# Third convolution of a graph network: ScalarE's side pieces trade places with its copies of the sums, and row loads wait for half a buffer

## The chip, the cores and the metric

The kernel runs on one core of a Trainium2 chip. The metric is the device time of one launch in microseconds (us), the median of several runs.

## The reference

Two graph layers over 12,500 nodes of 32 features and 200,000 edges. The first layer is a chain of three spline convolutions. For each edge the position of the edge in a 5x5x5 grid gives eight weights (a product of three piecewise linear functions), the source row is multiplied by the matrices of the eight grid points, and the results are summed over the edges of a node:

```
def spline_conv(x, row, col, basis, idx, W, b):
    z = jnp.einsum('ni,kio->nko', x, W).reshape(N * K, Fout)
    gathered = z[col[:, None] * K + idx]
    msg = jnp.einsum('es,eso->eo', basis, gathered)
    out = jax.ops.segment_sum(msg, row, num_segments=N)
    return out / jnp.maximum(deg, 1.0)[:, None] + b
...
h = jax.nn.elu(spline_conv(ones, row, col, basis, idx, stn1_w, stn1_b))
h = jax.nn.elu(spline_conv(h, row, col, basis, idx, stn2_w, stn2_b))
h = jax.nn.elu(h @ stn3_w + stn3_b)
t = h @ stn4_w + stn4_b
new_pseudo = jnp.clip(pseudo + t[col] - t[row], 0.0, 1.0)
basis2, idx2 = spline_basis(new_pseudo)
return spline_conv(x, row, col, basis2, idx2, conv_w, conv_b)
```

The second convolution has 64 features in and out, the third has 32. The second layer is an attention layer with a gated update. Only the second and third convolutions run the code that is changed.

## The kernel before

Edges are ranked by the node that sums them, so that the rows of an edge lie in device memory in the order of that node. A convolution is one program block with five engines in loops over 98 blocks of 128 nodes (`NB`). Each block has two halves (q is 0 or 1), and each half has 16 windows of 4 nodes. A window is a run of 128 rows that starts at a prefix sum.

- GpSimd gathers the feature rows of all edges, 128 at a time (L942, 1568 gathers), and stores four gathers at a time into `rows` (L949). It follows no other engine; the loads follow it through the semaphore `done`.
- SyncE (SP) issues the loads of the windows from `rows` into `rin`: for each half it waits until the same half of the block before has been spread (L996), and then issues 16 loads, with one read of 8 offsets into registers (L998) ahead of each 8 (L1003). In the third convolution one broadcast load `trow` ends the half (L1007). `rin` has one buffer for each half.
- VectorE makes, for each half: the difference to the node number (L1089), the match `mark` (L1069), the edge's moved position `pos` (L1102 to L1119), eight pieces of `spread` (L1061, feature times match, one for every two windows), the piecewise linear functions `hat` (L1123), `plane` (L1074) and `basis` in two parts (L1079). Six of the eight spreads come ahead of `hat`. Ahead of the half it waits for its loads and for TensorE to have finished the same half of the block before (L1089). Ahead of `hat` it waits for ScalarE's side pieces.
- ScalarE makes the side pieces in six instructions from `pos` (`make_sides`, L655 to L660), copies the sums from PSUM, eight copies for each half (`take_sums`, L1273), and at the block's end copies the mixed result (`take_block`, L1283, L1286).
- TensorE multiplies `basis` by `spread` for 16 windows of a half (L1187) into four PSUM banks of two windows each, so it runs at most four banks ahead of the copies. When both halves are copied it mixes them with the weights (L1201), and then needs ScalarE's L1283 before its last product (L1209), after which the next block begins.

Each engine runs its instructions in the order in which they are written. In the second convolution `make_sides` does nothing, since its functions come with the row.

Of the kernel before, what the change touches and what calls it, by code (L numbers as in the profile page):

```python
# [16 lines left out]
NB = -(-N // P)  # L17
# [41 lines left out]
def bc(ap, shape):  # L59
    return ap.to_broadcast(shape)  # L60
# [591 lines left out]
def hat_sides(act, c, pos, hat, sides, bend, bent, count, ready):  # L652

    for j, knot, scale in ((0, 0, -4.0), (4, 1, 4.0)):
        act.activation(hat[:, :, :, j], pos, ACT.Relu, bias=c.knots[:, knot:knot + 1], scale=scale)  # L655
    for k, knot, scale in ((0, 2, -4.0), (1, 3, 4.0)):
        act.activation(sides[:, :, :, k], pos, ACT.Relu, bias=c.knots[:, knot:knot + 1], scale=scale)
    act.activation(bend, pos, ACT.Abs, bias=c.knots[:, 3:4], scale=4.0).then_inc(bent, 1)
    act.wait_ge(bent, count)
    act.activation(hat[:, :, :, 2], bend, ACT.Relu, bias=c.knots[:, 0:1], scale=-1.0).then_inc(ready, 1)  # L660
# [197 lines left out]
def flow_conv(nc, c, d, sem, name, turn, table, width, feats, outs, weight, conv_out, moved):  # L858
# [9 lines left out]
    sp_turn = sem(f"{name}_sp_turn")  # L868
# [3 lines left out]
    spread_made = sem(f"{name}_spread_made")  # L872
# [9 lines left out]
    pieces = GW2 // 2  # L882
# [13 lines left out]
    with nc.Block() as block, ExitStack() as ctx:  # L896
# [82 lines left out]
        @block.sync  # L979
        def _(sp):  # L980
            offsets.load(sp)
            if moved is None:
                sp.dma_start(bias2[:, :], broadcast_row(d.stn2_b, HID)).then_inc(b_loaded, 16)
                sp.dma_start(w3[:, :], d.stn3_w).then_inc(b_loaded, 16)
                sp.dma_start(b3[:, :], d.stn3_b.rearrange("(o a) -> o a", a=1)).then_inc(b_loaded, 16)
                sp.dma_start(w4[:, :], d.stn4_w).then_inc(b_loaded, 16)
                sp.dma_start(b4[:, :], d.stn4_b.rearrange("(a o) -> a o", a=1)).then_inc(b_loaded, 16)
            sp.dma_start(wsb[:, :, :], weight).then_inc(weight_loaded, 16)

            def load_windows(o, b):  # L990
                landed = sp.value_load(need[0:1, bass.ds(b, 1)], min_val=1, max_val=slots)
                sp.wait_ge(done, landed)
                sp.sem_inc(sp_turn, 1)
                for q in range(2):

                    sp.wait_ge(spread_made, (o * NB + b) * (2 * pieces) + (q + 1) * pieces)  # L996
                    for half in range(2):
                        _, offs = nc.values_load_multi_w_load_instructions(  # L998
                            offsets.now[0:1, bass.ds(b * NW + (q * 2 + half) * G, G)], engines=(sp.engine,),
                            min_val=0, max_val=EP,  # L1000
                            skip_runtime_bounds_check_because="prefix sums of EP counts, kept under EP by a pass's step")
                        for w in range(G):
                            sp.dma_start(rin[:, q, half * G + w, :],  # L1003
                                         d.rows[bass.ds(offs[w], P), first_word:first_word + words])\
                                .then_inc(loaded[q], 16)
                    if moved is not None:
                        sp.dma_start(trow[:, q, :, :].rearrange("p n k -> p (n k)"),  # L1007
                                     bc(moved[bass.ds(b * P + q * GW2 * WN, GW2 * WN), :]
                                        .rearrange("n k -> (n k)").unsqueeze(0), [P, GW2 * WN * 4]))\
                            .then_inc(loaded[q], 16)  # L1010

            n = sp.value_load(c.passes[0], min_val=1, max_val=EP // P)
            with sp.Fori(0, n) as o:
                offsets.next_pass(sp, o)

                sp.wait_ge(need_ready, o + 1)
                sp.sem_inc(sp_turn, 1)
                sp.wait_ge(spread_made, o * (NB * 2 * pieces) + 2 * pieces)
                sp.sem_inc(sp_turn, 1)
                with sp.Fori(0, NB) as b:  # L1020
                    load_windows(o, b)
# [204 lines left out]
        def _(act):  # L1226
# [41 lines left out]
            with act.Fori(0, n) as o:  # L1268
                def take_sums(b, q):
                    item = o * NB + b  # L1270
                    for pp in range(q * pieces, (q + 1) * pieces):
                        act.wait_ge(summed, item * (2 * pieces) + 2 * pieces + pp + 1)
                        act.activation(  # L1273
                            sums[:, :, pp * 2 * WN:(pp + 1) * 2 * WN].rearrange("p f (k n) -> p k f n", n=WN),
                            acc[pp % BANKS][:, 0:pair].rearrange("p (k f n) -> p k f n", k=2, n=WN), ACT.Copy)\
                            .then_inc(taken, 1)
                        if not (isinstance(b, int) and b == 0):
                            follow(b - 1, item - 1, (q, pp - q * pieces))

                def take_block(b):  # L1280
                    item = o * NB + b
                    act.wait_ge(mixed, item + 1)
                    act.activation(mix_sb[0:strips * outs, :], mix[0:strips * outs, 0:P], ACT.Copy)\  # L1283
                        .then_inc(mixed_taken, 1)
                    act.wait_ge(turned, item + 1)
                    act.activation(conv_out[:, bass.ds(b, 1), :].rearrange("p b o -> p (b o)"), back[:, 0:outs],  # L1286
                                   ACT.Copy).then_inc(added, 1)

                def make_sides(b, q):
                    if moved is not None:  # L1290
                        m = (o * NB + b) * 2 + q
                        act.wait_ge(placed, m + 1)
                        hat_sides(act, c, pos[:, q, :, :], hat[:, q, :, :, :], sides[:, q, :, :, :], bend[:, :, :], bent,
                                  m + 1, sides_made)

                def block_of(b):
                    make_sides(b, 1)
                    take_sums(b, 0)
                    if not (isinstance(b, int) and b == NB - 1):
                        make_sides(b + 1, 0)  # L1300
                    take_sums(b, 1)
                    take_block(b)
                    if not (isinstance(b, int) and b == 0):
                        follow(b - 1, o * NB + b - 1, (2, 0))

                make_sides(0, 0)
                block_of(0)
                with act.Fori(1, NB - 1) as b:
                    block_of(b)
                block_of(NB - 1)  # L1310
                for k in range(2 * pieces + 1):
                    follow(NB - 1, o * NB + NB - 1, divmod(k, pieces))
# [5 lines left out]
def broadcast_row(row, n):  # L1318

    return bc(row.rearrange("(a n) -> a n", a=1), [P, n])  # L1320
# [610 lines left out]
```

## Time and profile before

| | us |
|---|---|
| median of 3 runs | 13772.33 |
| the runs | 13738.16 to 13816.77 |
| span of the profiled execution | 13681.2 |
| VectorE busy | 7727.2 (56%) |
| GpSimd busy | 7334.9 (54%) |
| TensorE matmul busy | 7155.1 (52%) |
| ScalarE busy | 2965.5 (22%) |

The page gives the span of the profiled execution and no further time of it; the median of the runs is 91.1 us above that span. No engine is busy over 56% of the whole, because the program has stages with different limits. The stage of the third convolution runs from about 7,585 us to about 10,800 us of the span, the second from about 4,240 us to 7,560 us. Each has a first stretch in which GpSimd gathers, and a second in which it has finished.

### The profile page before, as it was taken

What the parts mean: (1) busy time and instruction counts of PE and PEld (TensorE: products, weight loads), DVE (VectorE), ACT (ScalarE), POOL (GpSimd) and SP (SyncE); (2) the same over time, 40 slices, a digit from 0 to 9 for tenths busy, and PEclk for the clock granted to TensorE, in tenths of its full rate; (3) what the DMA queues carried; (4) which work ended last, traced back from release to release, by engine and by line L of the source; (5) the groups of instructions that cost most, each with busy time, mean ns of one, the idle gap of its engine ahead of it and who ended that gap; (6) DMA issues with size and microseconds to landing.
All of it is one profiled execution on the core that took longest, in us unless ns stands there. A gap on an engine that the chain in (4) does not pass through costs nothing. (4 is left out here: it accounts for less than half of the span.)

```text
span 13681.2 us, 203231 instructions
## 1 busy us (share of the span) xinstructions
PE 7155.1 (52%) x48670; PEld 6010.6 (44%) x48670; DVE 7727.2 (56%) x17337; ACT 2965.5 (22%) x9191; POOL 7334.9 (54%) x7456
## 2 busy tenths in 40 slices
PE   3466666664765777777899455555555500000000
PEld 2355555553664566555688444344455400000000
DVE  9744444443775445444577444343367546777777
ACT  0011111111222233222344222222234200010001
POOL 4256555552004888888400678777700066666663
PEclk9866666666887888888999656565588655555555
DMA  1200000006223333333322233232222211112121
GB/s 38 86 2 2 2 2 2 2 2 9 31 31 70 77 79 81 75 77 76 70 57 57 46 49 49 45 48 46 48 44 42 28 41 48 52 49 53 49 53 43
DMA packets 1774339, 603.40 MB, mean 44 GB/s; under 512 B 1584837, under 2 KB 1715365, under 8 KB 1774050
## 3 DMA queue, kind: packets, MB, share of 16 engines
q1 hardware_dynamic: 1062354, 307.85, 11.2%
q0 software_dynamic: 255648, 274.30, 9.8%
q10 hardware_dynamic: 456304, 20.89, 2.8%
q8 instruction: 11, 0.18, 0.0%
q14 instruction: 22, 0.18, 0.0%
HBM read 429.15 MB, written 172.95 MB: 44 GB/s over the span
## 5 line engine op out<-in xcount | busy, mean ns | idle before, releaser
L1187 PE MATMUL c_acc<-c_spread_sb,c_basis_sb 128*125 128x256 f32 (+1 forms) x12544 | 2813.1, 388 | 1026.1 <-issue 422.0
L1187 PEld LDWEIGHTS c_acc<-c_spread_sb,c_basis_sb 128*125 128x125 f32 x12544 | 2331.1, 234 | 1420.1 <-issue 722.1
L1554 POOL DMA_INDIRECT at_ring<-gat_table,at_place x1568 | 1583.9, 1010 | 1478.5 <-issue 1478.5
L606 POOL DMA_INDIRECT rec<-rk_rec,rk_place x1568 | 1615.2, 1030 | 1108.8 <-DVE rk_place L496 617.8
L942 POOL DMA_INDIRECT c_ring<-hid_table,c_at x1568 | 1638.8, 1045 | 478.7 <-issue 457.8
L942 POOL DMA_INDIRECT c_ring<-feat_table,c_at x1568 | 1562.7, 997 | 477.8 <-issue 464.1
L1061 DVE TENSOR_TENSOR c_spread_sb<-c_mark,c_rin 128x512 f32<-128x512 f32 (+1 forms) x3136 | 1745.3, 557 | 53.8
L1273 ACT ACTIVATE c_sums<-c_acc 125x512 f32<-125x512 f32 (+1 forms) x3136 | 1446.4, 489 | 1499.1 <-PE c_acc L1187 1135.8
L1201 PE MATMUL c_mix<-c_sums,c_w 125*64 125x128 f32 (+1 forms) x18816 | 1292.3, 304 | 539.7 <-issue 411.6
L1201 PEld LDWEIGHTS c_mix<-c_sums,c_w 125*64 125x64 f32 (+1 forms) x18816 | 1006.8, 140 | 828.6 <-issue 655.3
L1811 PE MATMUL gr_hps<-ident,gr_hs 128*32 128x128 f32 x98 | 29.9, 409 | 2469.5 <-issue 1907.8
L491 DVE CUSTOM_DVE_ANT_0 rk_junk_l<-rk_look_ps,rk_hi 128x98 bf16<-128x98 f32 x1568 | 402.9, 257 | 1318.2 <-remote 827.5
L551 PE MATMUL rk_look_ps<-rk_table,rk_lo_t 128*128 128x98 f32 x3136 | 901.3, 421 | 378.4 <-DVE rk_before L491 319.1
L1811 PEld LDWEIGHTS gr_hps<-ident,gr_hs 128*32 128x32 f32 x98 | 6.4, 109 | 2483.9 <-issue 1918.6
L937 POOL COPY c_at<-dst_at 128x16 uint32 (+1 forms) x196 | 57.4, 293 | 1871.5 <-POOLq L1870 1870.7
L551 PEld LDWEIGHTS rk_look_ps<-rk_table,rk_lo_t 128*128 128x128 f32 x3136 | 697.5, 288 | 502.5 <-DVE rk_before L491 395.1
L1723 DVE TENSOR_REDUCE at_sums<-at_prod 128x128 f32<-128x5248 f32 x98 | 873.3, 8912 | 25.8 <-issue 16.7
L527 PE MATMUL rk_rows_ps<-ident,rk_cols 128*128 128x128 f32 x3152 | 763.9, 387 | 6.0 <-ACT rk_cols L561 5.7
L584 ACT ACTIVATE rk_table<-rk_run_ps 128x98 f32<-128x98 f32 x784 | 195.9, 250 | 2167.5 <-PE rk_run_ps L546 1211.3
L527 PEld LDWEIGHTS rk_rows_ps<-ident,rk_cols 128*128 128x128 f32 x3152 | 658.5, 290 | 7.9 <-ACT rk_cols L561 7.9
L486 DVE SCALAR_TENSOR_TENSOR rk_junk<-rk_rows_ps,src_f,rk_earlier 128x128 bf16<-128x128 f32 (+1 forms) x1568 | 647.8, 413 | 2.8 <-PE rk_rows_ps L527 2.8
L1040 DVE SCALAR_TENSOR_TENSOR mt_v<-hid,rdeg,mt_bias 128x64 f32<-128x64 f32 x98 | 28.0, 285 | 1082.0 <-issue 679.9
(357 smaller groups left out, 10706.8 us busy)
## 6 DMA issues: line engine op xcount, KB each, us to landing
c_rin<-rows SPq DMA_DIRECT2D x3136, 42.0 KB
c_rin<-rows SPq DMA_DIRECT2D x3136, 20.0 KB
rows<-c_ring POOLq DMA_DIRECT2D x392, 128.0 KB
rows<-rk_blank SPq DMA_DIRECT2D x112, 252.0 KB
rows<-c_ring POOLq DMA_DIRECT2D x392, 72.0 KB
rows<-at_ring SPq DMA_DIRECT2D x196, 144.0 KB
rec<-rk_rec,rk_place POOLq DMA_INDIRECT x1568
c_ring<-hid_table,c_at POOLq DMA_INDIRECT x1568
```

The source lines that it names most:

```text
L486: dve.scalar_tensor_tensor(junk[:, u, j // 2, odd:2 * odd + 1, :], rows[:, u, j - odd:j + 1, :], c.src[:, bass.ds(g * G + j, 1)], earlier[ ...
L491: dve.tensor_tensor_reduce(junk_l[:, u, j, :], look[:, j % 2, 0:NB], hi_hot[:, u, j, :], 1.0, 0.0, ALU.mult, ALU.add, before[:, u, j:j + 1 ...
L527: last = pe.matmul(rows[:, u, j, :], bc(cols[:, u, j:j + 1], [P, P]), c.ident[:, :], start=True, stop=True)
L551: pe.matmul(look[:, j % 2, 0:NB], lo_t[:, u, j, :], table[:, k % 2, :], start=True, stop=True).then_inc(looked, 1)
L606: pool.indirect_dma_start(out=d.rec, out_offset=bass.IndirectOffsetOnAxis(ap=place[:, u, j:j + 1], axis=0), in_=rec[:, u, j, :], in_offset ...
L942: pool.indirect_dma_start(out=ring[:, u, j, :], out_offset=None, in_=table, in_offset=bass.IndirectOffsetOnAxis(ap=at[:, h, u, j:j + 1], a ...
L1061: dve.tensor_tensor(spread[:, q, w, :, :], bc(mark[:, q, w, :].unsqueeze(2), [P, 2, feats, WN]), bc(rin[:, q, w, 0:feats].unsqueeze(3), [P ...
L1187: last = pe.matmul(acc[pp % BANKS][:, (w % 2) * WN * feats:(w % 2 + 1) * WN * feats], basis[:, q, w, :, :].rearrange("p a b -> p (a b)"), ...
L1201: last = pe.matmul(mix[k * outs:(k + 1) * outs, 0:P], wsb[:, f, :], sums[:, f, :], start=(i == 0), stop=(i == each - 1))
L1273: act.activation(sums[:, :, pp * 2 * WN:(pp + 1) * 2 * WN].rearrange("p f (k n) -> p k f n", n=WN), acc[pp % BANKS][:, 0:pair].rearrange(" ...
L1554: pool.indirect_dma_start(out=ring[:, u, j, :], out_offset=None, in_=d.gat_table, in_offset=bass.IndirectOffsetOnAxis(ap=place[:, u, j:j + ...
L1723: dve.tensor_reduce(sums[:, v, :], prod[:, v, :, :, :].rearrange("p s h f -> p (h f) s"), X, ALU.add)\
```

## The change

Two edits. In `load_windows`, SyncE waits ahead of each 8 windows and for the four spreads of those windows alone, where it waited once for all eight spreads of the half. In `block_of`, the side pieces of half 1 come behind the copies of half 0, and the side pieces of the next block's half 0 behind the copies of half 1.

```diff
@@ -992,9 +992,10 @@
                 for q in range(2):
-
-                    sp.wait_ge(spread_made, (o * NB + b) * (2 * pieces) + (q + 1) * pieces)
                     for half in range(2):
+
+                        sp.wait_ge(spread_made, (o * NB + b) * (2 * pieces) + q * pieces + (half + 1) * (pieces // 2))
+                        sp.sem_inc(sp_turn, 1)
                         _, offs = nc.values_load_multi_w_load_instructions(
@@ -1294,11 +1295,11 @@
                 def block_of(b):
+                    take_sums(b, 0)
                     make_sides(b, 1)
-                    take_sums(b, 0)
+                    take_sums(b, 1)
                     if not (isinstance(b, int) and b == NB - 1):
                         make_sides(b + 1, 0)
-                    take_sums(b, 1)
                     take_block(b)
```

ScalarE's instructions at the place where block 0 of the third convolution ends and the loop over the other blocks begins, before the change (`c3_hat`, `c3_sides` and `c3_bend` are the side pieces, `c3_sums` the copies of sums, `c3_mix_sb` and `sum3` the block's end):

```order
L1272 REGISTER_ALU
L1273 ACTIVATE c3_sums<-c3_acc3 125x2x32x4
L1283 ACTIVATE c3_mix_sb<-c3_mix 128x128
L1286 ACTIVATE sum3<-c3_back 128x32
L1308 UNCONDITIONAL_BRANCH
L1308 ISA
L655 ACTIVATE c3_hat<-c3_pos,knots 128x48 x2
L657 ACTIVATE c3_sides<-c3_pos,knots 128x48 x2
L658 ACTIVATE c3_bend<-c3_pos,knots 128x48
L660 ACTIVATE c3_hat<-c3_bend,knots 128x48
L1272 ISA
L1273 ACTIVATE c3_sums<-c3_acc0 125x2x32x4
```

and after it:

```order
L655 ACTIVATE c3_hat<-c3_pos,knots 128x48 x2
L657 ACTIVATE c3_sides<-c3_pos,knots 128x48 x2
L658 ACTIVATE c3_bend<-c3_pos,knots 128x48
L660 ACTIVATE c3_hat<-c3_bend,knots 128x48
L1284 ACTIVATE c3_mix_sb<-c3_mix 128x128
L1287 ACTIVATE sum3<-c3_back 128x32
L1309 UNCONDITIONAL_BRANCH
L1309 ISA
L1274 ACTIVATE c3_sums<-c3_acc0 125x2x32x4
L1273 REGISTER_ALU
L1274 ACTIVATE c3_sums<-c3_acc1 125x2x32x4
```

The loop began with the side pieces of half 1 and now begins with the copies of half 0; ahead of the block's end stood a copy, and now stand the side pieces of the next block.

SyncE's instructions between the first and the second 8 loads of a half in the third convolution, before the change (`c3_off_now` holds the offsets):

```order
L1003 DMA c3_rin<-rows 128x40
L998 ISA
L998 TENSOR_LOAD c3_off_now
L1003 ISA
L1003 DMA c3_rin<-rows 128x40
```

and after it:

```order
L1004 DMA c3_rin<-rows 128x40
L997 REGISTER_ALU
L999 ISA
L999 TENSOR_LOAD c3_off_now
L1004 ISA
L1004 DMA c3_rin<-rows 128x40
```

A register operation for the wait's value is added; the wait itself rides on the next instruction.

## Rows read from the trace of the kernel before

**Rows 1.** Windows: ScalarE's L1283, once a block; columns stretch, length, busy (count), granted clock, DMA share, GB/s
```profile
7585.00:9955.00 2370.00, 16.07 (x58) 0.60 0.30 48
...
9960.00:10800.00 840.00, 10.80 (x39) 0.83 0.24 41
```
**Rows 2.** Timeline of GpSimd, third convolution's first and last gather: start, length, engine, line
```profile
7585.78 1.02 POOL L942 DMA_INDIRECT c_ring<-feat_table,c_at  x1 [0.87 <-POOL c_at L937]
...
9954.29 0.95 POOL L942 DMA_INDIRECT c_ring<-feat_table,c_at  x1 [0.30 <-issue]
```
**Rows 3.** Timeline of SyncE, one block after the gathers
```profile
10181.34 8.98 SPq L1003 DMA_DIRECT2D c_rin<-rows  x16
10190.51 0.33 SPq L1007 DMA_DIRECT2D c_trow<-move  x1
10192.96 8.87 SPq L1003 DMA_DIRECT2D c_rin<-rows  x16
...
10203.25 8.98 SPq L1003 DMA_DIRECT2D c_rin<-rows  x16
```
**Rows 4.** Waits of SyncE, 9960 to 10800: total, times, longest
```profile
SPq L998 <- DVE c_spread_sb L1061: 0.3, 1, 0.3
```
**Rows 5.** Instructions of SyncE by line, 9960 to 10800: ns min/median/max
```profile
L996 SPq ALU_OP  x38: 37/37/37, 9961.1 to 10772.1; - x38
...
L993 SPq EVENT_SEMAPHORE  x37: 17/17/17, 9972.8 to 10761.7; - x37
```
**Rows 6.** Waits of VectorE for the loads, 9900 to 10900
```profile
DVE c_rel L1089 <- DMA c_trow<-move: 145.3, 75, 2.8
```
**Rows 7.** Timeline of ScalarE, one block while GpSimd gathers
```profile
9302.08 0.28 ACT L1283 ACTIVATE c_mix_sb<-c_mix 128x128 f32<-128x128 f32 x1 [17.27 <-remote]
...
9304.05 0.60 ACT L655 ACTIVATE c_hat<-c_pos,knots 128x48 f32<-128x48 f32 x2 [0.22 <-issue]
...
9315.39 0.94 ACT L1273 ACTIVATE c_sums<-c_acc 125x256 f32<-125x256 f32 x3 [1.80 <-PE c_acc L1187]
9318.70 0.60 ACT L655 ACTIVATE c_hat<-c_pos,knots 128x48 f32<-128x48 f32 x2 [2.37 <-DVE c_pos L1119]
...
9320.21 0.64 ACT L1273 ACTIVATE c_sums<-c_acc 125x256 f32<-125x256 f32 x2
...
9328.36 0.38 ACT L1273 ACTIVATE c_sums<-c_acc 125x256 f32<-125x256 f32 x1 [1.84 <-remote]
9341.23 0.28 ACT L1283 ACTIVATE c_mix_sb<-c_mix 128x128 f32<-128x128 f32 x1 [12.49 <-remote]
```
**Rows 8.** Timeline of TensorE, the same block
```profile
9303.14 5.31 PE L1187 MATMUL c_acc<-c_spread_sb,c_basis_sb 128*125 128x128 f32 x24
...
9313.65 1.22 PE L1187 MATMUL c_acc<-c_spread_sb,c_basis_sb 128*125 128x128 f32 x4 [0.29 <-issue]
9315.83 2.92 PE L1187 MATMUL c_acc<-c_spread_sb,c_basis_sb 128*125 128x128 f32 x12 [0.97 <-issue]
9320.62 3.78 PE L1187 MATMUL c_acc<-c_spread_sb,c_basis_sb 128*125 128x128 f32 x16 [1.88 <-issue]
9328.80 2.35 PE L1201 MATMUL c_mix<-c_sums,c_w 125*32 125x128 f32 x36 [4.39 <-issue]
```
**Rows 9.** Timeline of VectorE, the same block
```profile
9305.80 0.27 DVE L1123 SCALAR_TENSOR_TENSOR c_hat<-c_hat,c_sides 128x96 f32<-128x96 f32 x1 [16.78 <-issue]
...
9307.55 2.44 DVE L1079 TENSOR_TENSOR c_basis_sb<-c_plane,c_hat 128x1000 f32<-128x1000 f32 x2
```
**Rows 10.** Waits of TensorE, 7700 to 9850
```profile
PE c_acc L1187 <- issue: 374.7, 266, 11.8
...
PE c_acc L1187 <- ACT c_sums L1273: 83.4, 59, 3.9
```
**Rows 11.** Waits of VectorE for the loads, 7700 to 9850
```profile
DVE c_rel L1089 <- DMA c_trow<-move: 88.0, 26, 8.3
```
**Rows 12.** Windows: the second convolution after its gathers, busy of PE, PEld, DVE, ACT, POOL
```profile
7000.00:7500.00 500.00, 482.16 (x4201) 410.23 (x4200) 362.94 (x591) 234.33 (x567) 0.00 (x0) 1.00 0.28 57
```

## The prediction, made before the changed kernel ran

> **What bounds the kernel now.** I began with the page's sum. No engine is busy for more than 56% of the span, so the share of busy time does not say what an edit is worth. The edits reach two stages only, and I read the limits of each from windows, waits and timelines.
>
> I cut each stage in two by GpSimd's gathers, and let ScalarE's L1283, which runs once a block, count the blocks. In the third convolution the gathers run from 7,585 to 9,955 us [rows 2]. In these 2,370 us 58 blocks end, one in 40.9 us, and the mean granted clock is 0.60, so TensorE runs mostly at 1.2 GHz of its 2.4 [rows 1]. The other 98 - 58 = 40 blocks come after them at 840 / 39 = 21.5 us each [rows 1]. The gathers do not set the pace of the first stretch: their whole work for 98 blocks takes these 2,370 us, 24.2 us for a block's share, and the blocks need 40.9. But they end at a fixed time, since GpSimd waits for nobody. What a faster block earns in the gather stretch is that more blocks are done when the slow stretch ends.
>
> After the gathers SyncE sets the pace. Its timeline shows one half's 16 loads from 10181.34, `trow` at 10190.51, the other half's from 10192.96, and the next round from 10203.25 [rows 3]. The round is 21.9 us and has no room in it: 8.98 + 8.87 us are the two batches, and between a batch and the next stand `trow`, the loop and the reads of registers. SyncE waited for the spreads once in this stretch, 0.3 us in total [rows 4]. VectorE, in its turn, waited 145.3 us for `trow` [rows 6]. So the edge that the first edit relaxes is never late there.
>
> During the gathers the picture is another one. I take one block whose length of 39.2 us (L1283 at 9302.08 and at 9341.23) is near the mean [rows 7]. Side pieces of half 1 run from 9304.05 to the start of `hat` at 9305.80 [rows 9]. TensorE starts half 0 at 9303.14, and ends its 32 matmuls just before 9313.65, where half 1 begins (16 windows make 32 rows of L1187, and four banks hold 16 of them) [rows 8]. The copies of half 0 end at 9315.39 + 0.94 = 9316.33. Then ScalarE waits 2.37 us for the next block's position, makes its side pieces from 9318.70, and copies half 1 from 9320.21 to 9328.74 [rows 7]. TensorE had run 16 matmuls of half 1 ahead, stood 1.88 us, ran the other 16 in 3.78 us, and began to mix at 9328.80 [rows 8]. The last 12.5 us, to 9341.23, are mixing and the hand-over to ScalarE, which the change does not touch. The reader is to see in the waits of TensorE that "issue" holds 374.7 us of what L1187 stood, and ScalarE's copies only 83.4 us [rows 10]. TensorE stands more because its own instructions come late than because ScalarE's order holds it.
>
> The second convolution after its gathers is TensorE's: 482.2 of 500 us busy at full clock [rows 12].
>
> **The change, part by part.** The price of a microsecond first. If a block during the gathers takes d us less, 58 x d / 40.9 = 1.42 x d more blocks are done at 9,955 us, and each saves 21.5 us: 30.5 us for each microsecond.
>
> *The split wait of SyncE.* It adds for each half one register operation (37 ns) and one semaphore increment (17 ns) [rows 5]; the wait rides on an instruction that is there already. That is 2 x 54 = 108 ns a block, in the open where SyncE sets the pace: 40 x 0.108 = +4.3 us. The bounds are nothing, and 0.5 us a block (+20 us) should a wait that passes cost as much as the whole step from `trow` to the next load beyond the read of the registers. I take +4.3. Behind each wait stand 8 loads and `trow` of the same half, and behind them the other half's. None is queued behind a later point than before, since the last wait of a half asks for what the only one asked for. In the second convolution the same 108 ns lie beside TensorE, which is the bound; if that cover were gone, 98 x 0.108 = 11 us.
>
> What it moves: the first 8 loads go when four spreads are made, ahead of the wait for the side pieces, which was 16.78 us long in the block shown [rows 9]. This can pay only during the gathers, where VectorE waited 88.0 us for loads over 54 blocks, 1.6 us a block [rows 11]. Most of that lies in half 1, where VectorE then waits for ScalarE anyway, as in the block shown. All on the path and all removed would be 1.6 x 30.5 = -50 us, none is 0. I take 0.3 us a block, -9 us.
>
> *ScalarE's order, after the gathers.* The engine that sets the pace waits for neither engine whose order moves, so 0. The cover is the 145.3 / 40 = 3.6 us a block that VectorE waits for `trow`; side pieces take 1.65 us, so a delay of one set stays beneath it. If the cover were gone, it would cost up to 1.65 x 40 = 66 us.
>
> *ScalarE's order, during the gathers.* I redo the block shown. Removed: the side pieces of half 1 no longer stand ahead of the copies of half 0, and those of the next block no longer ahead of the copies of half 1, so the 1.88 us stall goes. Added: half 1 of TensorE cannot start at 9313.65 any more, because its `basis` waits for `hat`, `hat` for the side pieces, and these for the last copy of half 0. With the copies of half 0 ending at 9316.33 as now (the stalls are TensorE's issue), the side pieces end at 9318.2 and `hat` starts at 9318.3. From `hat` to the first part of `basis` is 9307.55 + 1.22 - 9305.80 = 2.97 us [rows 9], so TensorE starts half 1 at 9321.3. Its 32 matmuls at 3.78 / 16 = 0.236 us take 7.6 us, and the last copy 0.5: it mixes at 9329.4 where it mixed at 9328.8. That is +0.6 us. What was overlapped before (16 matmuls run ahead) pays for what is gained by the freer copies.
>
> Bounds: if ScalarE's copies of half 1 keep their present 9328.74 - 9320.21 = 8.53 us from the first sum at 9322.2, the mixing starts at 9330.8, +2.0 us. If half 0 gains the whole 1.65 us of the side pieces ahead of it, and the 1.88 us stall goes without the later start costing anything, it is -3.5 us. Half of the 1.65 us is what I expect half 0 to gain, since its first copies come sooner but its last follow TensorE's issue: 0.6 - 0.8 = -0.2. I take 0: the two sides cancel within what one block can tell. The side pieces of the next block now stand ahead of L1283; they have the 12.5 us of mixing to run in, and are hidden.
>
> How far a queue helps: in the block shown TensorE ran 24 matmuls without a gap in 5.31 us after it had stood, and then gaps begin [rows 8]. The Trainium skill ("Advanced Engine Details and Errata", section Engine Queue Depths) gives TensorE a queue of 64 and ScalarE one of 8; the bursts agree with a queue that fills during a wait. By the rule the 32 matmuls and their weight loads after the new wait would run without a gap at TensorE's own 5.31 / 24 = 0.22 us, 7.1 us in place of 7.6, and the sum would be 15 us lower.
>
> **The sum**: +4.3 - 9 + 0 = about -5 us. Against the profiled execution it is 13681.2 - 5 = 13676 us of span. The median lies 91.1 us above the span, which I leave as it is: 13,767 us, and I say 13,765. The three runs of before spread over 0.6%, so a measurement of this kernel tells less than 0.5% (69 us) hardly from no change.
>
> **The rivals.**
> *The copies are what slows the gather stretch.* Then freeing them gives the 3.5 us a block: -107 + 4 = -103 us, 13,669. For it: ScalarE's side pieces wait for VectorE in the middle of the copies every block. Against it: 83.4 us against 374.7 [rows 10], that is 1.5 us a block for the copies.
> *Half 1 starts late.* VectorE's `hat` of half 1 now waits for TensorE's whole half 0 and its eight copies, so half 0 and half 1 of TensorE stand one behind the other with 5 us between them. The price is 2.5 us a block, somewhat over the +2.0 bound if the instructions come late as well: +76 + 4 = +80 us, 13,852. It decides from 2.2 us a block (2.2 x 30.5 = 67, with the 4 of SyncE over 0.5%). For it: TensorE's 16 early matmuls of half 1 are lost in each block. Against it: the stall behind them.
> *The stretch after the gathers gets shorter*, because the loads and not their issue are late. All 3.6 us a block of VectorE's wait gone is 40 x -3.6 = -145 us, 13,627. Against it: SyncE's wait of 0.3 us in 840 [rows 4].
> *The change hardly does what it says*: after the gathers that is my forecast, since no wait is left to relax.
>
> **How the numbers follow.** Forecast 0.48, copies 0.24, late half 1 0.22, shorter free stretch 0.06. The forecast's own range is 13,700 to 13,830. To leave 2 in 10 outside, the whole range takes in most of both main rivals: 13,660 to 13,855. Faster by over 0.5% is 0.24 + 0.06 = 0.30, slower 0.22, between them 0.48.
>
> **What would show it.** Right: after the gathers still 21.5 to 21.7 us a block and SyncE's batches back to back; during them 57 to 59 blocks; VectorE's wait ahead of L1123 of half 1 shorter at its start but ended by a later ScalarE; waits of L1089 for `trow` fewer. TensorE would begin L1187 of half 1 about 5 us after half 0 ends, and not be stopped in its middle. Wrong: over 61 or under 55 blocks at 9,955 us, which would mean the copies or the late half 1 decided, or a pace other than 21.5 us after the gathers.

## The result, and the profile after

The changed kernel takes 13,833.2 us (median of 15 runs, 13,782 to 13,957), the kernel before 13,748.6 us beside it (15 runs, 13,611 to 13,838). The ratio is 1.0079, 95% interval 1.0057 to 1.0100: slower by 85 us. The forecast was no change (13,765). The time lies in the range; the case that it fell into, slower by over 0.5%, was held at 0.22. Ratios here and below leave out single executions in the chip's slower state, of which there were two (14,969 us with the extra loads beside the mixing, and one of the kernel before).

The page of the changed kernel begins:

```profile
span 13846.3 us, 204407 instructions
...
PE 7144.8 (52%) x48670; PEld 6046.9 (44%) x48670; DVE 7714.4 (56%) x17337; ACT 3021.7 (22%) x9191; POOL 7334.1 (53%) x7456
```

The windows of the changed kernel by L1284, which is L1283 of before (columns as in [rows 1]), cut at the first and last gather of the second and of the third convolution:

```profile
4230.00:6686.00 2456.00, 16.37 (x59) 0.81 0.38 77
6686.00:7644.00 958.00, 10.83 (x39) 1.00 0.28 55
7644.00:10014.00 2370.00, 15.28 (x55) 0.63 0.30 47
10014.00:10948.00 934.00, 11.76 (x43) 0.77 0.23 40
```

The first two rows for the kernel before:

```profile
4238.00:6697.00 2459.00, 17.18 (x62) 0.83 0.38 78
6697.00:7585.00 888.00, 9.97 (x36) 1.00 0.27 56
```

and the same four for a second profiled execution of the kernel before, taken later:

```profile
4247.00:6692.00 2445.00, 16.35 (x59) 0.83 0.40 78
6692.00:7637.00 945.00, 10.80 (x39) 0.99 0.29 55
7637.00:10008.00 2371.00, 16.07 (x58) 0.61 0.32 48
10008.00:10856.00 848.00, 11.09 (x40) 0.83 0.24 41
```

Read by the first two traces alone, the change cost 3 blocks in the second convolution's gather stretch and 3 in the third's. The second trace of the kernel before forbids that reading: it too has 59 blocks in the second convolution. One execution scatters by about as much as the effect, so the place of the loss had to come from variants timed many times beside the kernel before.

What the trace of the changed kernel does show is steady. Its SyncE after the gathers, against [rows 3]:

```profile
10304.79 9.02 SPq L1004 DMA_DIRECT2D c_rin<-rows  x16
10314.01 0.33 SPq L1008 DMA_DIRECT2D c_trow<-move  x1
10315.35 9.09 SPq L1004 DMA_DIRECT2D c_rin<-rows  x16
10324.64 0.33 SPq L1008 DMA_DIRECT2D c_trow<-move  x1
10327.15 9.02 SPq L1004 DMA_DIRECT2D c_rin<-rows  x16
```

The batches are back to back as forecast, but a round takes 10327.15 - 10304.79 = 22.36 us. Every round of the stretch takes 22.34 to 22.36, against 21.91 before: 0.44 us more. SyncE's added instructions there, with their recorded lengths (against [rows 5]):

```profile
L997 SPq ALU_OP  x113: 37/37/37, 10063.0 to 10895.4; - x113
...
L998 SPq EVENT_SEMAPHORE  x150: 17/17/17, 10063.1 to 10895.5; - x150
```

One block while GpSimd gathers (third convolution), ScalarE first (against [rows 7]):

```profile
8946.23 0.28 ACT L1284 ACTIVATE c_mix_sb<-c_mix 128x128 f32<-128x128 f32 x1 [14.64 <-remote]
...
8958.31 0.59 ACT L655 ACTIVATE c_hat<-c_pos,knots 128x48 f32<-128x48 f32 x2
...
8976.56 0.38 ACT L1274 ACTIVATE c_sums<-c_acc 125x256 f32<-125x256 f32 x1 [1.84 <-remote]
8987.45 0.28 ACT L1284 ACTIVATE c_mix_sb<-c_mix 128x128 f32<-128x128 f32 x1 [8.97 <-remote]
```

and TensorE (against [rows 8]):

```profile
8947.25 4.62 PE L1188 MATMUL c_acc<-c_spread_sb,c_basis_sb 128*125 128x128 f32 x20
...
8963.24 4.86 PE L1188 MATMUL c_acc<-c_spread_sb,c_basis_sb 128*125 128x128 f32 x28 [7.75 <-issue]
8968.88 0.70 PE L1188 MATMUL c_acc<-c_spread_sb,c_basis_sb 128*125 128x128 f32 x4 [0.78 <-issue]
8977.00 2.35 PE L1202 MATMUL c_mix<-c_sums,c_w 125*32 125x128 f32 x36 [7.41 <-issue]
```

Half 1 now starts 16.0 us after half 0 (8963.24 - 8947.25), where it was 10.5 in [rows 8], and its matmuls run with one short gap where half 1 stood 1.88 us in its middle before (32 of them in 6.34 us, where the forecast had counted 7.6). The gap ahead of half 1 is 7.75 us. The prediction's signs named "about 5 us", but its own sum (half 0 ends 0.29 us ahead of 9313.65, half 1 begins at 9321.3) gives 7.9. In the waits of TensorE (7750 to 9900) the copies have gone from the 83.4 us of [rows 10] to 15.0, and waits for `basis`, of which the trace of before has none in that stretch, are there instead:

```profile
PE c_acc L1188 <- issue: 385.2, 123, 12.3
PE c_acc L1188 <- DVE c_basis_sb L1080: 138.4, 20, 11.4
PE c_acc L1188 <- ACT c_sums L1274: 15.0, 18, 2.2
```

So both sides of ScalarE's exchange are in the trace: the freer copies and the late half 1. What they add up to over all blocks stands further down.

### The profile page after: what moved, and what is told of

The parts are those of the page before. It is cut to its first block and busy times, and to the rows that moved or that the text cites. A ratio compares the mean times of both kernels' runs of the same rounds, so it can differ in the third digit from the quotient of the medians.

```text
span 13846.3 us, 204407 instructions
## 1 busy us (share of the span) xinstructions
PE 7144.8 (52%) x48670; PEld 6046.9 (44%) x48670; DVE 7714.4 (56%) x17337; ACT 3021.7 (22%) x9191; POOL 7334.1 (53%) x7456
## 5 line engine op out<-in xcount | busy, mean ns | idle before, releaser
L1188 PE MATMUL c_acc<-c_spread_sb,c_basis_sb 128*125 128x256 f32 (+1 forms) x12544 | 2756.7, 389 | 1080.4 <-DVE c_basis_sb L1080 522.5
L1274 ACT ACTIVATE c_sums<-c_acc 125x512 f32<-125x512 f32 (+1 forms) x3136 | 1498.2, 490 | 2115.9 <-PE c_acc L1188 1404.1
L1202 PE MATMUL c_mix<-c_sums,c_w 125*64 125x128 f32 (+1 forms) x18816 | 1326.1, 297 | 680.1 <-issue 544.4
L1724 DVE TENSOR_REDUCE at_sums<-at_prod 128x128 f32<-128x5248 f32 x98 | 873.3, 8911 | 23.1 <-issue 13.5
L1124 DVE SCALAR_TENSOR_TENSOR c_hat<-c_hat,c_sides 128x96 f32<-128x96 f32 x196 | 52.6, 268 | 1437.1 <-issue 1075.0
```

The lines of the kernel that those rows point to most:

```text
L1188: last = pe.matmul(acc[pp % BANKS][:, (w % 2) * WN * feats:(w % 2 + 1) * WN * feats], basis[:, q, w, :, :].rearrange("p a b -> p (a b)"), ...
L1202: last = pe.matmul(mix[k * outs:(k + 1) * outs, 0:P], wsb[:, f, :], sums[:, f, :], start=(i == 0), stop=(i == each - 1))
L1274: act.activation(sums[:, :, pp * 2 * WN:(pp + 1) * 2 * WN].rearrange("p f (k n) -> p k f n", n=WN), acc[pp % BANKS][:, 0:pair].rearrange(" ...
L1724: dve.tensor_reduce(sums[:, v, :], prod[:, v, :, :, :].rearrange("p s h f -> p (h f) s"), X, ALU.add)\
```

## The experiments

Fifteen runs were made in four groups: thirteen variants, the whole change again and the kernel before again. In the first three groups the kernel before took about 13,100 us (13,101.7, 13,098.2 and 13,116.9), in the fourth 13,746.8, as in the first comparison. Each ratio is to the kernel before of the same group. Brackets hold the 95% interval. My theory after the result was that the added SyncE instructions or the earlier loads cost the time; the rival was ScalarE's new order (the late half 1). In the expectations, theory A is ScalarE's order, B the split wait, C the loads that run beside TensorE's mixing, D the price of the added instructions, and E the batch broken in two, wherever it runs.

**The split wait alone**, ScalarE in its old order:

```diff
-                    sp.wait_ge(spread_made, (o * NB + b) * (2 * pieces) + (q + 1) * pieces)
                     for half in range(2):
+                        sp.wait_ge(spread_made, (o * NB + b) * (2 * pieces) + q * pieces + (half + 1) * (pieces // 2))
+                        sp.sem_inc(sp_turn, 1)
```

> SyncE's split wait alone (in the second and third convolution), ScalarE's order as before. Theory A (the new order of ScalarE makes the gather stretch of the third convolution slower, the split costs only its own instructions): ratio to before 1.001 to 1.003 (40 blocks after the gathers at +0.44 us = 18 us, at most as much again). Theory B (the split wait itself is the loss: loads are issued earlier and spread over more of the block, beside TensorE's mixing during the gathers, in both convolutions): 1.005 to 1.008, with 59 instead of 62 blocks of the second convolution done when its gathers end.

Measured 1.0061 [1.0035, 1.0086]: most of the loss, as theory B has it. The block counts that the expectations of this group name do not tell the theories apart: 67 blocks of the second convolution are done at the end of its gathers here, and 69, 68 and 68 in the traces of the other three.

**ScalarE's new order alone:**

```diff
-                    make_sides(b, 1)
                     take_sums(b, 0)
+                    make_sides(b, 1)
+                    take_sums(b, 1)
                     if not (isinstance(b, int) and b == NB - 1):
                         make_sides(b + 1, 0)
-                    take_sums(b, 1)
```

> ScalarE's new order alone, SyncE's single wait as before. Theory A: 1.005 or more, 55 instead of 58 blocks of the third convolution done at the gathers' end, and 21.9 us a block after them as before. Theory B: 0.998 to 1.003.

Measured 1.0016 [0.9994, 1.0039]. The late half 1 of the rivals, +80 us, would be 1.006 and is out; so are the copies, at -103 us or 0.9925.

**The added instructions without the earlier loads.** Each 8 loads get a wait and an increment, but both waits of a half ask for all 8 spreads:

```diff
                     for half in range(2):
+                        sp.wait_ge(spread_made, (o * NB + b) * (2 * pieces) + (q + 1) * pieces)
+                        sp.sem_inc(sp_turn, 1)
```

> SyncE waits ahead of each 8 loads, but each time for all eight spreads, so no load goes earlier than before; ScalarE's order as before. This is the price of the added instructions alone. Both theories: about +0.44 us a block after the gathers of the third convolution (22.3 us against 21.9), ratio 1.000 to 1.002; under theory B it is clearly below the split-only run, under theory A equal to it.

Measured 1.0035 [1.0012, 1.0058], above the 1.000 to 1.002 that both theories gave it, and its interval overlaps that of the split alone. It tells the theories apart only in part.

**The whole change with the split in the third convolution alone** (`moved` is None in the second):

```diff
+                        if moved is not None or half == 0:
+                            sp.wait_ge(spread_made, (o * NB + b) * (2 * pieces) + q * pieces
+                                       + ((half + 1) * (pieces // 2) if moved is not None else pieces))
+                            sp.sem_inc(sp_turn, 1)
```

> The whole change, but with the split wait in the third convolution only; the second has its single wait as before. Theory A: as the whole change, 1.006 to 1.009. Theory B: half the loss comes from the second convolution, so 1.003 to 1.005, with 62 blocks of the second convolution at its gathers' end.

Measured 1.0016 [0.9991, 1.0041], below what either theory gave. This points to the second convolution, which the prediction had costed at nothing. I had not looked there.

**The whole change once more**, in the second group:

> The whole change once more, beside the others on one chip. If the parts add up (split wait alone 1.0061, new order 1.0016, both without the second convolution's split 1.0016), this is 1.006 to 1.009. If it is near 1.000 on this chip, the 1.0079 measured first belongs to the chip's state and not to the change.

Measured 1.0062 [1.0040, 1.0085], beside 1.0079 in the first comparison.

**The split in the second convolution alone**, ScalarE's order as before (the edit above with `moved is None`):

> The split wait in the second convolution only, everything else as before. Theory C (the loss sits in the second convolution's gather stretch: with the split, half a buffer's loads go after spread 4, ahead of VectorE's wait for the end of the block before, and so run beside TensorE's mixing and the hand-over to ScalarE, which they slow): 1.004 to 1.008. Theory A (the loss is the third convolution's new order): 1.000 to 1.001.

Measured 1.0075 [1.0055, 1.0094]: all of the loss with neither edit in the third convolution.

**Do loads beside the mixing cost by themselves?** Four loads that nothing reads are added to each block of both convolutions, issued by ScalarE after its last copy of sums, so that they run beside TensorE's mixing:

```diff
                     take_sums(b, 1)
+                    extra_loads(o * NB + b)
                     take_block(b)
```

> The kernel before with four more loads a block in both convolutions, issued by ScalarE where it has copied the last sums and would only wait for TensorE's mixing; nothing reads them. Issuing four is about 4 x 0.5 us, beneath the mixing's 8 to 14 us. Theory C (loads issued beside the mixing slow it): 1.003 or more, and more than the same loads issued at a block's start. Without it: 1.000 to 1.002.

The control issues the same four loads after `take_block`, when the mixing is over:

```diff
                     take_block(b)
+                    extra_loads(o * NB + b)
```

> The same four loads a block, issued after ScalarE's last copy of the block, when TensorE begins the next block's matmuls. ScalarE's 2 us of issue now stand ahead of its next copies, with TensorE four banks ahead (3.5 us at 1.2 GHz), so at most 1 us a block is in the open: 1.000 to 1.004. Theory C: below the run with the loads beside the mixing. A theory by which any load costs the same: equal to it or above.

Measured 1.0046 [1.0023, 1.0068] beside the mixing and 1.0090 [1.0060, 1.0120] at the block's start. The control should have been the cheaper one. After `take_block` ScalarE's issue stands ahead of what TensorE needs next: the third convolution took 2,926.8 us there against 2,839.2 with the loads at the mixing. That is one trace of each, and the reason is argued, not shown. The pair changes two things at once and decides nothing. Both variants also make ScalarE issue the loads and wait for the last ones, so not even the 0.46% can be put down to the loads alone.

**Which half of the second convolution?** Four variants ran together. The instructions without the earlier loads, in the second convolution:

```diff
+                        if moved is None or half == 0:
+                            sp.wait_ge(spread_made, (o * NB + b) * (2 * pieces) + q * pieces
+                                       + (pieces if moved is None else pieces))
+                            sp.sem_inc(sp_turn, 1)
```

> Second convolution only: SyncE waits ahead of each 8 loads, each time for all eight spreads (the added instructions without any earlier load); the rest as before. Theory D (the loss of the split in the second convolution, 1.0075, is the price of the added instructions): 1.005 or more. Theory C (it is the earlier loads): 1.000 to 1.002.

Measured 1.0012 [0.9985, 1.0039]: the added instructions by themselves are not the loss. (In the variants that split the second convolution alone, and in this one, the third has one increment more for each half, at `half == 0`, and its loads wait as before.) The split of half 0 alone:

```diff
+                        if moved is None and q == 0 or half == 0:
+                            sp.wait_ge(spread_made, (o * NB + b) * (2 * pieces) + q * pieces
+                                       + ((half + 1) * (pieces // 2) if moved is None and q == 0 else pieces))
+                            sp.sem_inc(sp_turn, 1)
```

> Second convolution only, split wait for half 0 alone. Its first 8 loads now go after spread 4, ahead of VectorE's wait for the end of the block before, beside TensorE's mixing. Theory C: nearly the whole loss is here, 1.005 to 1.008. Theory D: half of it, 1.003 to 1.004.

Measured 1.0103 [1.0068, 1.0138], more than either theory gave and more than the 1.0075 of both halves, though the intervals overlap. Half 1 alone (`q == 1`):

> Second convolution only, split wait for half 1 alone. VectorE's first four spreads of half 1 come after its wait for the end of the block before, so the 8 loads go only a few microseconds earlier. Theory C: 0.999 to 1.002. Theory D: half of the loss, 1.003 to 1.004.

Measured 1.0019 [0.9994, 1.0044]. The split in the third convolution alone, ScalarE in its old order:

> The split wait in the third convolution only, ScalarE's order as before. If the parts add up (split in both 1.0061, in the second alone 1.0075), this is 0.997 to 1.001: the earlier loads of the third convolution may gain what VectorE waits for them during the gathers (88 us over 54 blocks, partly on the path) against 0.44 us a block after them (18 us). Over 1.003 would mean that the parts do not add.

Measured 1.0016 [0.9996, 1.0035], just above its expectation. So the split does measurable harm in one place: the first 8 loads of half 0 of the second convolution. Late waits (1.0012) and early loads (1.0103) there are of one group, and their intervals are apart. What is special there is VectorE's order. After four spreads of that half it waits for the end of the block before (`mt_v`), while TensorE mixes. In the half-0 variant:

```profile
5305.55 0.28 DVE L1043 SCALAR_TENSOR_TENSOR mt_v<-hid,rdeg,mt_bias 128x64 f32<-128x64 f32 x1 [14.00 <-ACT hid L1289]
...
5324.84 2.86 DVE L1064 TENSOR_TENSOR c_spread_sb<-c_mark,c_rin 128x512 f32<-128x512 f32 x4
5341.66 0.30 DVE L1043 SCALAR_TENSOR_TENSOR mt_v<-hid,rdeg,mt_bias 128x64 f32<-128x64 f32 x1 [13.96 <-issue]
```

Spreads 5 to 8 come after a wait of 14 us. Before the change all 16 loads of half 0 waited for the eighth; now 8 go ahead of it. SyncE in the same block, and TensorE with ScalarE around it:

```profile
5323.16 14.63 SPq L1006 DMA_DIRECT2D c_rin<-rows  x20
```

```profile
5323.44 5.69 PE L1204 MATMUL c_mix<-c_sums,c_w 125*64 125x128 f32 x90 [0.69 <-issue]
...
5333.37 0.43 PE L1209 MATMUL c_back<-hid,ident 128*128 x2
...
5340.02 0.28 ACT L1286 ACTIVATE c_mix_sb<-c_mix 128x128 f32<-128x128 f32 x1 [16.64 <-remote]
```

From the start of the mixing to ScalarE's copy of it (5340.02) lie 16.6 us, and 20 loads run in it. In a block of the kernel before there are 11, all left over from the previous half, and they end well ahead of that copy (SyncE's row first, in a window that opens with the mixing):

```profile
5063.30 6.09 SPq L1003 DMA_DIRECT2D c_rin<-rows  x11
```

```profile
5063.00 6.87 PE L1201 MATMUL c_mix<-c_sums,c_w 125*64 125x128 f32 x121 [1.82 <-issue]
...
5072.01 0.43 PE L1206 MATMUL c_back<-hid,ident 128*128 x2
...
5078.99 0.28 ACT L1283 ACTIVATE c_mix_sb<-c_mix 128x128 f32<-128x128 f32 x1 [16.04 <-remote]
```

The two single blocks are as long from the mixing to the copy (16.6 and 16.0 us), so the length has to be read from many.

**The test of it: one spread later.** If the moment of these 8 loads is the cause, and not the split as such, then asking for five spreads instead of four puts them behind `mt_v` and takes the loss away, with every instruction kept. Against the half-0 variant:

```diff
-                                       + ((half + 1) * (pieces // 2) if moved is None and q == 0 else pieces))
+                                       + ((5 + 3 * half) if moved is None and q == 0 else pieces))
```

> Second convolution only, split wait for half 0 alone, but the first 8 loads wait for five spreads in place of four. The fifth spread is made right after VectorE's wait for the end of the block before, so the loads go at the start of a block and not beside the mixing and the hand-over. Theory C (loads beside the mixing and the hand-over slow these): the loss goes, 0.997 to 1.003, and the loads counted between TensorE's last mixing matmul and ScalarE's copy fall from 2.6 a block to under 0.5. Theory E (it is the batch broken in two, whatever the place): about as the split of half 0 with four spreads, 1.007 to 1.013.

Measured 1.0025 [0.9993, 1.0058], against 1.0103 [1.0068, 1.0138] with four. The intervals are apart, but the two ran in different groups, and the version with four was never timed on the chip of the fourth group, where the gather stretches are longer. SyncE's row in one block's mixing falls back from 20 loads to 13:

```profile
5189.24 8.75 SPq L1006 DMA_DIRECT2D c_rin<-rows  x13
```

The same in the whole change:

```diff
-                        sp.wait_ge(spread_made, (o * NB + b) * (2 * pieces) + q * pieces + (half + 1) * (pieces // 2))
+                        sp.wait_ge(spread_made, (o * NB + b) * (2 * pieces) + q * pieces
+                                   + (5 + 3 * half if moved is None and q == 0 else (half + 1) * (pieces // 2)))
```

> The whole change with five spreads in place of four for half 0 of the second convolution. Theory C: from the 1.0062 to 1.0079 of the whole change down to what is left of it without the second convolution, 0.999 to 1.004. Theory E: unchanged, 1.006 to 1.009.

Measured 1.0027 [0.9998, 1.0056], against 1.0079 for the change itself: by the medians two thirds of the loss are gone with one constant. These two ratios also come from different groups, and their intervals just meet (1.0056, 1.0057); with the 1.0062 [1.0040, 1.0085] of the second group they overlap. No version beat the kernel before.

**The kernel before, traced once more**, for the scatter of single traces:

> The kernel before, for its trace on this chip. All theories: 68 to 70 blocks of the second convolution and 76 to 80 of the third done when their gathers end, against 62 and 58 in the first trace.

It took 13,731.8 us; its windows stand in the section above. The expectation was missed: it took the chip for one like those of the groups before, and the trace has 59 and 58 blocks where it named 68 to 70 and 76 to 80.

Means over all blocks of the second convolution's gather stretch (4,350 to 6,600 us, n blocks of one trace each) show where the loads went. "Mixing" runs from the first L1201 to the last, "hand-over" from there to L1283:

| variant (group) | n | loads beside mixing | loads in hand-over | mixing us | hand-over us | period us |
|---|---|---|---|---|---|---|
| before, first trace | 58 | 11.3 | 0.05 | 11.96 | 5.65 | 38.95 |
| before, second trace (4) | 56 | 11.3 | 0.0 | 12.95 | 5.47 | 40.2 |
| changed kernel, first comparison | 55 | 14.5 | 0.6 | 13.46 | 6.60 | 40.67 |
| five spreads (4) | 58 | 11.1 | 0.0 | 12.49 | 5.43 | 38.9 |
| whole change, five spreads (4) | 56 | 10.5 | 0 | 12.96 | 5.61 | 40.15 |
| late waits, second (3) | 65 | 12.5 | 0.1 | 10.8 | 3.8 | 34.35 |
| half 0 alone (3) | 62 | 14.9 | 2.6 | 11.6 | 5.03 | 36.38 |
| half 1 alone (3) | 63 | 12.1 | 0.1 | 11.5 | 4.1 | 35.6 |
| split in the third alone (3) | 62 | 11.9 | 0.0 | 11.4 | 4.5 | 35.9 |
| order alone (1) | 65 | 12.0 | 0.05 | 11.0 | 3.9 | 34.8 |
| split wait alone (1) | 63 | 14.2 | 0.9 | 11.4 | 4.6 | 35.8 |
| whole change again (2) | 64 | 14.1 | 1.1 | 10.5 | 4.2 | 34.5 |
| split in the second alone (2) | 63 | 13.8 | 1.1 | 10.7 | 4.4 | 35.1 |

The five rows with an early split of half 0 (the changed kernel, half 0 alone, and the last three) carry two to five more loads beside mixing and hand-over. Their hand-over tends to be longer: 6.60 us against 5.43 to 5.65 where a block takes about 39 us and more, and 4.2 to 5.0 against 3.8 to 4.5 on the faster chips, where the two sorts overlap. The traces do not show the loss itself. A loss of 98 us is 4 blocks that are left for after the gathers, at 24.47 us each. But the four early-split traces of the first three groups have 66 to 70 blocks done at that point, and the six others without extra loads 67 to 70. Part of it is chance: the four traced executions took 38 to 59 us less than the medians of their variants. The loss is shown by the medians, and its place by which variant has it.

Two other places are ruled out by the traces. After the gathers a block of the second convolution takes 24.46 to 24.47 us in all 17 traces, with the split or without. And the gathers are not visibly slowed by the earlier loads: those of the second convolution take 2,468 us with half 0 split alone and 2,466 to 2,480 in the other three of its group.

## Why the prediction was wrong, step by step

*The step that failed* is the sentence "In the second convolution the same 108 ns lie beside TensorE, which is the bound; if that cover were gone, 98 x 0.108 = 11 us". It costed the edit there by its instructions, and read the cover from the stretch after the gathers [rows 12], where it holds (24.47 us a block in every trace). The edit also moves the first 8 loads of each half, and for half 0 the place they move to lies beside mixing and hand-over in the gather stretch, which I had not read for this convolution. The runs show the split there at +0.75% [1.0055, 1.0094], some 98 us of 13,098, its half 0 alone at +1.03%, and its instructions alone at +0.12%, not told from nothing. In the prediction "what it moves" was asked of the third convolution only, and the sign held open was a gain.

*The register operation and the increment*: four times too small, though within the bound of +20 us. Rounds of SyncE after the third convolution's gathers take 21.91 us before; 22.05 in the variants with one more increment a half; 22.19 with two more a half (late waits in both convolutions); 22.35 in the change, whose waits also need two more register operations a block. That makes (22.05 - 21.91) / 2 = 0.07 us for an increment and (22.35 - 22.19) / 2 = 0.08 us for a register operation, where the trace records 17 and 37 ns [rows 5]. And I had counted two increments a block where there are four (150 rows of L998 in some 37 blocks). The sum is 4 x 0.07 + 2 x 0.08 = 0.44 us a block, 40 x 0.44 = 18 us, where the prediction took 4.3.

*SyncE sets the pace after the gathers, ScalarE's order is worth 0 there*: right. The variant with the order alone has the 21.91 us round of before to the hundredth, and the batches of the change are back to back. (The 21.5 us a block of the prediction counts 39 ends of blocks in a cut of the stretch. The round is 21.91, so its price of a microsecond is 2% low.)

*ScalarE's order during the gathers, 0*: the number is right within what is measured (the order alone is 1.0016 [0.9994, 1.0039], and the rivals' -0.75% and +0.6% lie outside), the way to it only in part. TensorE's waits for the copies fell from 83.4 to 15.0 us, half 1 began 5.5 us later in the block shown, and it ran almost through, as worked out. But the means over all blocks of the third convolution's gather stretch (54 to 78 blocks a trace, us) show two terms that the prediction did not have. The first column runs from TensorE's first product of half 0 to its first of half 1, the second from the same start to the first of the mixing; the others are as in the table above.

| third convolution, ScalarE's order | half 0 to half 1 | half 0 to mixing | mixing | hand-over | period |
|---|---|---|---|---|---|
| old: before twice, five spreads | 9.8 to 10.3 | 24.2 to 24.8 | 7.8 to 7.9 | 5.9 to 6.3 | 38.9 to 39.6 |
| new: changed kernel; whole change, five spreads | 16.6; 15.9 | 26.0; 26.0 | 9.0; 8.0 | 5.0; 3.6 | 41.1; 38.7 |
| old, seven traces of groups 1 to 3 | 7.3 to 8.1 | 19.4 to 20.7 | 4.9 to 5.4 | 3.4 to 4.2 | 29.3 to 31.0 |
| new, three traces of groups 1 to 3 | 13.2 to 13.5 | 20.8 to 21.3 | 6.1 to 6.2 | 1.8 to 2.4 | 29.7 to 30.8 |

The mixing starts 1.1 us later on the faster chips and 1.6 us later on the slower ones, where the sum had +0.6 with a bound of +2.0. The mixing itself takes 0.7 to 0.9 us more. Against both stands a hand-over about 1.8 us shorter. The prediction had said of the last 12.5 us, mixing and hand-over, that the change does not touch them. That the whole comes to nearly nothing is in part luck, and why the hand-over is shorter is open.

*The earlier loads in the third convolution, -9 us*: no gain was seen. The split there alone is 1.0016 [0.9996, 1.0035], +21 us of 13,117; on that chip only 20 blocks come after the gathers, so 0.44 us a round explain 9 us of it. The rest is not told from nothing. VectorE's wait for `trow` during the gathers did fall, from the 88.0 us of [rows 11] to

```profile
DVE c_rel L1090 <- DMA c_trow<-move: 6.1, 4, 2.5
```

and no gain was measured for it. In the same stretch VectorE stood 1,261 us in total ahead of `hat` (L1124), against 681 before. An earlier load could only lengthen that wait.

*The marks set for "wrong"*: the 55 blocks at the end of the third convolution's gathers are the edge of what I had named (under 55), and would have been read as a late half 1. The whole change with five spreads has the same code in that convolution and speaks against this: its third convolution took 3,218.2 us, against 3,217.9 for the kernel before in the same group. But the 3,302.5 us in the trace of the changed kernel are no common scatter either. The four other traces of executions near 13,700 us (the kernel before twice, five spreads twice) lie between 3,206 and 3,218. In that one trace the larger part of the loss stands in the third convolution. It is not known why.

*What stays open.* That early loads in half 0 of the second convolution cost time is shown by variants of one group. That the place beside mixing and hand-over does it rests on half 1, which costs nothing measurable, and on the versions with five spreads, timed in another group. For chips like that of the first comparison no version with the split in one convolution was timed with four spreads, so there the place of the loss rests on five spreads alone. How the loads cost is not shown. They run beside TensorE's mixing and the hand-over to ScalarE, both of which stand in short gaps put down to "issue" and "remote", while GpSimd gathers. The longer hand-over could also be what lets more loads fall into it. I could not show from single traces that a block with more loads in its last 3 us has the longer hand-over, and the variant with four extra loads (+0.46%) had no longer mixing and hand-over in its one trace.

## What to carry to other kernels

When a wait is relaxed, look at where the work that it releases will run, in every stage that shares the code, and not only at who waited for it: here 8 loads sent four spreads earlier cost 0.75 to 1.03%, and brought no measured gain where they removed a wait that another wait covered. In a loop where the issuing engine sets the pace, price an added instruction by the difference of two rounds, not by the length recorded for it. Before reading a loss of a few blocks from two traces, take a second trace of the kernel before. And when a sum of two sides comes to zero, check the terms over many blocks: here a zero was right with two terms missing.

## What the runs showed of the hardware

- In SyncE's loop of loads after the gathers a semaphore increment costs 0.07 us and a register operation 0.08 us (rounds of 21.91, 22.05, 22.19 and 22.35 us), against recorded lengths of 17 and 37 ns.
- While GpSimd gathers, TensorE's mixing stands in gaps that recur about every 0.75 us and are put down to "issue". A stretch of the changed kernel, where two or three matmuls stand between gaps:

```profile
5259.13 0.38 PE L1202 MATMUL c_mix<-c_sums,c_w 125*64 125x128 f32 x3 [0.23 <-issue]
5259.90 0.34 PE L1202 MATMUL c_mix<-c_sums,c_w 125*64 125x128 f32 x2 [0.40 <-issue]
5260.65 0.33 PE L1202 MATMUL c_mix<-c_sums,c_w 125*64 125x128 f32 x2 [0.42 <-issue]
5261.40 0.44 PE L1202 MATMUL c_mix<-c_sums,c_w 125*64 125x128 f32 x3 [0.41 <-issue]
```

After the gathers the kernel before runs the same product without a gap:

```profile
7101.40 7.21 PE L1201 MATMUL c_mix<-c_sums,c_w 125*64 125x128 f32 x128 [0.69 <-ACT c_sums L1273]
```

- The kernel before took 13,100 us in three groups, and 13,750 us in the fourth and in the first comparison. By the traces of the variants most of the difference lies in the gather stretches: a block of the second convolution every 34 to 36 us against 39 to 41, one of the third every 29 to 32 against 39 to 41. The rhythms after the gathers are the same in both, 24.47 us a block in the second convolution and a round of SyncE of 21.91 us in the third.
